# Eight-step inverse roots of a windowed-attention stack: vector ops rewritten as reductions over column pairs, and a new order of the work

## The edit

The roots' eight steps work on a buffer of eight columns for each root. Multiplications and additions of two operands become a `tensor_reduce` (product or sum) over neighbouring columns; the factor 0.25 of the last step becomes a reciprocal written to four columns and a sum of five, so that the result is four times the root, and the constants of the rotary tables (8.0 and 1 to 2.0 and 0.25) and layer norm's gamma (times 0.25, on GpSimd, once) take the factor back. The floor and the epsilon are put in memory once and taken in by a reduction with max or sum. Layer norm's two roots of a pair ride along as two more columns in the chain of one unit (unit 2(m+2)+1); the last ones, with no unit left, go alone. The guess stays a `tensor_scalar`. The order of the work on all engines is new, with the loop's turns from -1 to 16 in place of -1 to 20; the diff below shows VectorE's order whole and leaves out that of the others.

```diff
-def root_step(dve, bufs, x, floor, plus, i):
-
-    arg, y, t = bufs
-    if i == 0:
-        return dve.tensor_scalar(arg, x, floor, plus, ALU.max, ALU.add)
+def root_step(dve, work, rn, i):
+
+
     if i == 1:
-        return dve.tensor_scalar(y.bitcast(I32), arg.bitcast(I32), -0.5, RSQRT_GUESS, ALU.mult, ALU.add)
-    if i == 2 or i == 5:
-        return dve.tensor_tensor(t, arg, y, ALU.mult)
-    if i == 3 or i == 6:
-        return dve.reciprocal(t, t)
+        return dve.tensor_scalar(work[:, :, 0].bitcast(I32), work[:, :, 1].bitcast(I32), -0.5, RSQRT_GUESS,
+                                 ALU.mult, ALU.add)
+    if i == 2:
+        return dve.tensor_reduce(work[:, :, 3], work[:, :, 0:2], AX.X, ALU.mult)
+    if i == 3:
+        return dve.reciprocal(work[:, :, 3], work[:, :, 3])
     if i == 4:
-        return dve.tensor_tensor(y, y, t, ALU.add)
-    return dve.scalar_tensor_tensor(y, y, 0.25, t, ALU.mult, ALU.add)
+        return dve.tensor_reduce(work[:, :, 2], work[:, :, 0:4:3], AX.X, ALU.add)
+    if i == 5:
+        return dve.tensor_reduce(work[:, :, 7], work[:, :, 1:3], AX.X, ALU.mult)
+    if i == 6:
+        return dve.reciprocal(work[:, :, 3:7], work[:, :, 7:8].broadcast_to([P, work.shape[1], 4]))
+    return dve.tensor_reduce(rn, work[:, :, 2:7], AX.X, ALU.add)
 
 
...
-    ss = sb("ss", [P, 2, 2 * FH])
-    rn_arg = sb("rn_arg", [P, 2 * FH])
-    rn = sb("rn", [P, 2, 2 * FH])
-    rn_t = sb("rn_t", [P, 2 * FH])
+    ss = sb("ss", [P, 2, 2 * FH, 2])
+    root = sb("root", [P, 2 * FH + NB, 8])
+    rn = sb("rn", [P, 2, 2 * FH + NB])
...
-    mv = sb("mv", [P, 2, NB, 2])
-    ln_arg = sb("ln_arg", [P, NB])
-    ln_r = sb("ln_r", [P, 2, NB])
-    ln_t = sb("ln_t", [P, NB])
+    mv = sb("mv", [P, 2, NB, 3])
...
-    PAIRS = range(-1, 21)
+    def rooted_pair(n):
+
+        m = (n - 1) // NB - 2
+        return m if n % NB == 1 and 0 <= m < M else None
+
+    def root_steps(n):
+
+        return ROOT_STEPS * min(n, U) + sum(rooted_pair(i) is not None for i in range(min(n, U))) \
+            + ROOT_STEPS * sum(rooted_pair(i) is not None for i in range(U, n))
+
+    PAIRS = range(-1, 17)
...
+            for l in layers:
+
+                nc.gpsimd.tensor_scalar(l.gb[:, 0:1], l.gb[:, 0:1], 0.25, None, ALU.mult).then_inc(gamma_scaled, 1)
+            pool.wait_ge(gamma_scaled, DEPTH)
 
...
+            nc.vector.memset(ss[:], 1e-24).then_inc(floors_set, 1)
+            nc.vector.memset(mv[:], EPS).then_inc(floors_set, 1)
...
-                nc.vector.tensor_reduce(ss[:, n % 2, 0:FH], heads(q_sq[:]), AX.X, ALU.add).then_inc(q_summed, 1)
+                nc.vector.tensor_reduce(ss[:, n % 2, 0:FH, 0], heads(q_sq[:]), AX.X, ALU.add).then_inc(q_summed, 1)
...
-                nc.vector.tensor_reduce(ss[:, n % 2, FH:2 * FH], heads(k_sq[:]), AX.X, ALU.add).then_inc(k_summed, 1)
+                nc.vector.tensor_reduce(ss[:, n % 2, FH:2 * FH, 0], heads(k_sq[:]), AX.X, ALU.add).then_inc(k_summed, 1)
...
             def invert_norms(n, i):
                 if not 0 <= n < U:
                     return
-                if i:
-                    dve.wait_ge(rn_stepped, ROOT_STEPS * n + i)
-                else:
+                m = rooted_pair(n)
+                g = 2 * FH + NB if m is not None else 2 * FH
+                if i == 0:
                     dve.wait_ge(q_summed, n + 1)
                     dve.wait_ge(k_summed, n + 1)
-                if i == 1 and n >= 2:
+                    nc.vector.tensor_reduce(root[:, 0:2 * FH, 1], ss[:, n % 2], AX.X, ALU.max).then_inc(rn_stepped, 1)
+                    if m is not None:
+                        dve.wait_ge(stats_done, 2 * m + 2)
+                        nc.vector.tensor_reduce(root[:, 2 * FH:g, 1], mv[:, m % 2, :, 1:3], AX.X, ALU.add)\
+                            .then_inc(rn_stepped, 1)
+                    return
+                dve.wait_ge(rn_stepped, root_steps(n + 1) - ROOT_STEPS + i)
+                if i == ROOT_STEPS - 1 and n >= 2:
 
                     dve.wait_ge(q_scaled, n - 1)
-                root_step(nc.vector, (rn_arg[:], rn[:, n % 2, :], rn_t[:]), ss[:, n % 2, :], 1e-24, 0.0, i)\
-                    .then_inc(rn_stepped, 1)
+                root_step(nc.vector, root[:, 0:g, :], rn[:, n % 2, 0:g], i).then_inc(rn_stepped, 1)
+
+            def invert_deviations(m):
+                n = NB * (m + 2) + 1
+                if not 0 <= m < M or n < U:
+                    return
+                cols = slice(2 * FH, 2 * FH + NB)
+                dve.wait_ge(stats_done, 2 * m + 2)
+                nc.vector.tensor_reduce(root[:, cols, 1], mv[:, m % 2, :, 1:3], AX.X, ALU.add).then_inc(rn_stepped, 1)
+                for i in range(1, ROOT_STEPS):
+                    dve.wait_ge(rn_stepped, root_steps(n + 1) - ROOT_STEPS + i)
+                    root_step(nc.vector, root[:, cols, :], rn[:, n % 2, cols], i).then_inc(rn_stepped, 1)
 
...
-                    ins = nc.vector.bn_aggr(mv[:, r, i, :], stats[:, r, i, :])
+                    ins = nc.vector.bn_aggr(mv[:, r, i, 0:2], stats[:, r, i, :])
                 ins.then_inc(stats_done, 1)
-
-            def invert_deviations(m, i):
-                if not 0 <= m < M:
-                    return
-                if i:
-                    dve.wait_ge(ln_stepped, ROOT_STEPS * m + i)
-                else:
-                    dve.wait_ge(stats_done, 2 * m + 2)
-                root_step(nc.vector, (ln_arg[:], ln_r[:, m % 2, :], ln_t[:]), mv[:, m % 2, :, 1], 0.0, EPS, i)\
-                    .then_inc(ln_stepped, 1)
 
             def normalise(m):
                 if not 0 <= m < M:
                     return
                 t, r = NB * m % TILES, m % 2
-                dve.wait_ge(ln_stepped, ROOT_STEPS * (m + 1))
+                n = NB * (m + 2) + 1
+                dve.wait_ge(rn_stepped, root_steps(n + 1))
                 if m >= 2:
                     dve.wait_ge(xs_turned, m - 1)
                 for i in range(NB):
                     ins = nc.vector.tensor_scalar(xs[:, r, i, :], XH[:, t + i, :], mv[:, r, i, 0:1],
-                                                  ln_r[:, r, i:i + 1], ALU.subtract, ALU.mult)
+                                                  rn[:, n % 2, 2 * FH + i:2 * FH + i + 1], ALU.subtract, ALU.mult)
                 ins.then_inc(xs_ready, 1)
 
...
             for K in PAIRS:
-                sum_queries(2 * K - 2)
-                add_attention(2 * K - 5)
-                sum_keys(2 * K - 2)
-                invert_norms(2 * K - 2, 0)
-                scale_keys(2 * K - 3)
-                take_probs(2 * K - 4, 0)
-                gated(K - 4, 0)
-                invert_sums(2 * K - 4, 1)
-                split_tokens(2 * K - 1)
                 statistics(K - 3)
-                invert_norms(2 * K - 2, 1)
-                invert_deviations(K - 3, 0)
-                gated(K - 4, 1)
+                invert_norms(2 * K - 2, 7)
                 gated(K - 4, 2)
-                invert_deviations(K - 3, 1)
                 bias(2 * K - 3, 0)
+                bias(2 * K - 3, 1)
                 take_probs(2 * K - 4, 1)
-                invert_norms(2 * K - 2, 2)
-                invert_deviations(K - 3, 2)
-                for i in range(3, 8):
-                    invert_norms(2 * K - 2, i)
-                invert_deviations(K - 3, 3)
+                invert_sums(2 * K - 3, 0)
                 scale_keys(2 * K - 2)
-                bias(2 * K - 3, 1)
-                invert_sums(2 * K - 3, 0)
+                invert_deviations(K - 3)
+                sine_keys(2 * K - 1)
                 sine_queries(2 * K - 1)
-                sine_keys(2 * K - 1)
-                invert_deviations(K - 3, 4)
+                sum_queries(2 * K - 1)
                 invert_sums(2 * K - 3, 1)
-                invert_deviations(K - 3, 5)
                 add_mlp(K - 4)
-                sum_queries(2 * K - 1)
                 sum_keys(2 * K - 1)
-                invert_deviations(K - 3, 6)
+                take_probs(2 * K - 3, 0)
                 invert_norms(2 * K - 1, 0)
-                take_probs(2 * K - 3, 0)
                 split_tokens(2 * K)
                 bias(2 * K - 2, 0)
+                bias(2 * K - 2, 1)
+                for i in range(1, 3):
+                    invert_norms(2 * K - 1, i)
                 take_probs(2 * K - 3, 1)
-                invert_norms(2 * K - 1, 1)
-                invert_deviations(K - 3, 7)
-                for i in range(2, 4):
+                invert_norms(2 * K - 1, 3)
+                invert_sums(2 * K - 2, 0)
+                for i in range(4, 7):
                     invert_norms(2 * K - 1, i)
+                add_attention(2 * K - 4)
+                invert_norms(2 * K - 1, 7)
                 normalise(K - 3)
-                invert_norms(2 * K - 1, 4)
-                invert_sums(2 * K - 2, 0)
-                invert_norms(2 * K - 1, 5)
-                add_attention(2 * K - 4)
+                scale_keys(2 * K - 1)
```

(106 more changed lines are left out.)

1 line of the change is left out of this document (removed).

## What the kernel has to compute

```python
def l2norm(t):
    return t / jnp.clip(jnp.linalg.norm(t, axis=-1, keepdims=True), 1e-12)
...
h = shift_token(x)
q, k, v = jnp.split(h @ wqkv, 3, axis=-1)        # 8 heads of 64
q = l2norm(q) * qs
k = l2norm(k) * ksc
q, k = rotary_xpos(q, k)
o = local_attention(q, k, v)                     # window 64, q times 8.0, softmax
x = x + o @ wo
h = shift_token(x)
mu, var = h.mean(-1, keepdims=True), h.var(-1, keepdims=True)
h = (h - mu) / jnp.sqrt(var + 1e-05) * lg + lb
a, g = jnp.split(h @ w1 + b1, 2, axis=-1)
x = x + a * jax.nn.gelu(g, approximate=False) @ w2 + b2
```

## Where the time went without the edit

| what | value |
|---|---|
| times of three runs | 497.78, 499.72, 542.58 us (median 499.72) |
| profiled execution | 496.03 us; span on its slowest core 494.2 us |
| spans of the 8 cores | 491.5 to 494.2 us, granted TensorE clock 0.948 to 0.958 |
| busy in the span | PE 423.0, VectorE (DVE) 351.7, ScalarE (ACT) 324.5, GpSimd (POOL) 143.9 us |
| instructions | PE 3032, DVE 1217, ACT 841, POOL 131 |
| second stage | from about 275 us to the end |

### Its profile

How to read it: one execution, slowest core, us unless ns; L and a number is a source line. 1 busy time by engine, 2 the same in 40 slices (tenths; PEclk the granted TensorE clock), 3 DMA queues, 4 the chain that set the end, 5 groups by cost and what they waited for, 6 DMA issues and landing times. The chain is left out here.

```text
span 494.2 us, 9510 instructions; the slowest of 8 cores (491.5 to 494.2 us)
## 1 busy us (share of the span) xinstructions
PE 423.0 (86%) x3032; PEld 263.9 (53%) x3032; DVE 351.7 (71%) x1217; ACT 324.5 (66%) x841; POOL 143.9 (29%) x131
## 2 busy tenths in 40 slices
PE   0999999999999999999994859679696969887765
PEld 0335544544455545544563537567575757676554
DVE  3266666566655575687728778998999998999642
ACT  2586866676676675777502458578787877787731
POOL 0000031000000000000004576776767675767400
PEclk9999999999999999999997578989999999898997
DMA  7102222111001110111000110202020202020110
GB/s 210 45 24 53 74 56 57 52 51 28 8 25 44 43 45 1 43 43 45 23 22 0 41 25 3 55 1 44 2 45 1 55 1 56 2 44 3 22 33 21
DMA packets 22017, 17.87 MB, mean 36 GB/s; under 512 B 11300, under 2 KB 16336, under 8 KB 21968
## 3 DMA queue, kind: packets, MB, share of 16 engines
q1 hardware_dynamic: 21968, 17.26, 13.6%
HBM read 11.94 MB, written 0.59 MB: 25 GB/s over the span
## 5 line engine op out<-in xcount | busy, mean ns | idle before, releaser
L409 ACT ACTIVATE prob<-biased,negmax 128x512 f32<-128x512 f32 x128 | 91.5, 715 | 46.3 <-DVE negmax L478 46.1
L478 DVE CUSTOM_DVE_ANT_0 biased<-sc_ps,dist 128x512 f32<-128x512 f32 x128 | 81.1, 687 | 36.5 <-PE sc_ps L238 36.5
L249 PEld LDWEIGHTS pt_ps<-ident,prob 128*128 128x128 f32 x512 | 57.0, 141 | 43.3 <-issue 22.3
L488 DVE COPY PT<-pt_ps 128x512 f32<-128x512 f32 x64 | 44.2, 691 | 49.9 <-PE pt_ps L249 49.8
L249 PE MATMUL pt_ps<-ident,prob 128*128 128x128 f32 x512 | 68.7, 277 | 1.3 <-ACT PT L417 1.3
L1182 ACT ACTIVATE w_prob<-w_biased,w_negmax 128x128 f32<-128x128 f32 x128 | 50.1, 395 | 23.7 <-DVE w_negmax L1279 23.6
L238 PE MATMUL sc_ps<-kT,qT 64*128 64x512 f32 x256 | 64.7, 617 | 0.0
L266 PE MATMUL o_ps<-PT,V 128*64 128x512 f32 x256 | 62.2, 605 | 0.0
L776 POOL MEMSET w_kT<- 128x512 f32 x1 | 0.5, 524 | 186.2 <-POOLq L170 186.2
L417 ACT ACTIVATE PT<-pt_ps 128x512 f32<-128x512 f32 x64 | 38.1, 595 | 22.0 <-PE pt_ps L249 21.9
L827 POOL TENSOR_TENSOR w_prob<-w_prob,w_rinv 128x512 f32<-128x512 f32 x32 | 33.3, 1040 | 21.9 <-DVE w_rinv L1288 21.0
(11 more groups left out here) (155 smaller groups left out, 908.2 us busy)
## 6 DMA issues: line engine op xcount, KB each, us to landing
Rs<-r_rows SPq DMA_DIRECT2D x32, 128.0 KB, 3.1
w_V_even<-w_V SPq DMA_DIRECT2D x28, 128.0 KB, 2.3
thirds<-in_L_ffn_wqkv_dram SPq DMA_DIRECT2D x6, 256.0 KB, 3.2
r_rows<-rinvT SPq DMA_DIRECT2D x64, 1.0 KB
l_rope<-in_c_rope_dram SPq DMA_DIRECT2D x2, 512.0 KB, 5.0
l_w<-in_L_ffn_w_dram SPq DMA_DIRECT2D x2, 341.0 KB
X<-in_x_dram SPq DMA_DIRECT2D x2, 256.0 KB, 3.2
wqkv<-in_L_attn_Wq_dram SPq DMA_DIRECT2D x1, 512.0 KB, 5.7
```

The costliest lines, as they stand in the source:

```text
L249: ins = nc.tensor.transpose(pt_ps[:, h, q * P:(q + 1) * P], prob[:, g % 2, NT * h + q, k * P:(k + 1) * P], ident[:])
L409: nc.scalar.activation(prob[:, g % 2, i, :], biased[:, n % BIASED, :], ACT.Exp, bias=negmax[:, n:n + 1], scale=-1.0, accum_out=sums[:, g, ...
L478: nc.vector.tensor_tensor_reduce(out=biased[:, n % BIASED, :], in0=sc_ps[:, n % SC_BANKS, :], in1=dist[:, c:c + S], scale=slope(head), sca ...
L488: nc.vector.tensor_copy(PT[:, 1, n % PTN, :], pt_ps[:, 1, :]).then_inc(pt_copied[1], 1)
```

## Timing with the edit

The kernel now needs 1.3% less time.

The kernel after took 492.14 us (median of four executions, 491.10 to 493.19) against 499.11 us before (median of four, 497.78 to 542.58). The ratio is 0.987, with a 95% interval of 0.983 to 0.991: faster by 1.3%, clearly, but by less than half of what was forecast (483 us, 3.2%).

What follows compares the result with a forecast made beforehand. VectorE was taken to set the pace. Savings of 12.6 and 8 us, less 6.4 and perhaps 1 us, gave about 13 us net; with a few us from the new order, 498 us became 483 us, range 470 to 494 us.

Steps and rivals of the forecast that it cites:

- That VectorE sets the pace, at 23.80 us of 25: In a steady 25 us stretch VectorE is busy 23.80 us, against ScalarE 20.81, TensorE 20.23 and GpSimd 17.23 us.
- That small instructions of the kinds tensor_scalar and tensor_tensor are held up by GpSimd, and reductions and reciprocals are not: In the root steps: 16 columns of tensor_scalar take 610 ns, a two-column addition 896 ns, a 512-column reduction 674 ns.
- That the change takes 13 us off VectorE net: Over the kernel, 12.6 us from small steps and 8 us from layer norm's steps, less 6.4 and perhaps 1 us.
- the sum: VectorE's savings: step 0 5.8 us, products 1.6, layer norm's addition 5.2, its shared steps 8; costs 6.4 and perhaps 1.
- the bound of 250 ns: Upper bound taken for a free small VectorE instruction, from the reciprocal of 16 columns.
- the 0.4 us of the estimate: The last reciprocal, with 72 columns in place of 16, was estimated to cost 0.4 us x 16 = 6.4 us.
- its way to no gain: GpSimd holds up key scaling and guess instead, and dependent steps set the pace: 496 us; chance of within 2% 0.22.
- That most of what VectorE loses reaches the end: Of about 13 us off VectorE, not all need reach the end, as its load per pair comes near ScalarE's.
- That the order adds a few microseconds: An order fitted to the shorter chains should take back a few us of waits and of the pipeline's ends.

## Looking back

### Why the prediction was wrong

**The main cause.** The forecast took what VectorE saves for time that the kernel saves, with TensorE's clock left as it was. The runs showed two things in the way. First, GpSimd holds up VectorE's scaling of the keys and of layer norm's input, which gives back 13.7 us of the 25.2 us saved in the root steps. Second, once VectorE's part is shorter, the length of a turn of the loop hangs on TensorE's clock, which is at its lower level for a part of many turns. The clock's weight shows most plainly with the new operations alone in the old order: that kernel took 498.9 us against 498.0 us of the kernel before beside it, and with 16 transposes without use in TensorE's wait it took 489.7 us, its turn 22.9 in place of 24.6 us in the mean. In the measured kernel both together cost about 4 of the 9 us that are missing (492.1 us, and 488.1 us with the two scalings put later and TensorE kept busy); the other 5 us no run gave back.

**That VectorE sets the pace, at 23.80 us of 25.** Right for the steady turns of the kernel before, and shown: its steady turns take 24.2 to 24.4 us at clock 0.92 as at 1.00, and 24.3 us with TensorE kept busy. It did not stay so once VectorE was relieved.

**That small instructions of the kinds tensor_scalar and tensor_tensor are held up by GpSimd, and reductions and reciprocals are not.** Right. No line of reductions in the root chain has a mean over 215 ns in the kernel after, and with the old kinds put back in the new order the products went to 565 ns. The Trainium skill has the rule (GPSIMD Engine Reference, Key points: the interfaces to SBUF are shared with VectorE, with contention for instructions in a two-port mode or with two SBUF inputs), and SBUF — State Buffer, Who interferes with whom, adds that on trn2 a `tensor_reduce` never contends. By that rule, the traces agree.

**That the change takes 13 us off VectorE net.** This was the first step to fail. The roots gave more than forecast, 60.2 to 35.0 us. Of that, 6.9 us came from the first guess at the root, for which the sum had no term of its own: it stayed a `tensor_scalar`, but fell from 9.9 to 3.0 us in the new order, while it stayed at 10.0 us with the new operations in the old order. Small instructions that nothing holds up also took less than the bound of 250 ns, mostly 150 to 190 ns in the new chain. The wider reciprocal cost 0.3 us more each, near the 0.4 us of the estimate. But the sum held every other instruction fixed. Layer norm's scaling and the key scaling, both with operands in SBUF alone, grew by 13.7 us. The prediction had named the key scaling and the guess, as its way to no gain, and gave neither a term in the sum; the guess went the other way. Added up over its groups, VectorE fell from 223.4 to 210.7 us, so the 13 us nearly came out, but by luck: two errors that cancel. And that sum counts overlapping instructions twice. The time in which VectorE was busy fell by only 6.8 us (187.7 to 180.9 us).

**That most of what VectorE loses reaches the end.** This is the step that failed most. It had no term for TensorE's clock, though 8 of 32 turns of the kernel before already had the lower clock for a part. The operations alone took the roots from 60.2 to 47.3 us and the time did not move (ratio 1.001). TensorE waited 2.76 us in place of 2.31 us, ran at the lower clock behind that in 31 of 32 turns, and a turn stayed at 24.6 us in the mean. That the clock took the gain is shown, as TensorE kept busy brought it back. The Trainium skill (TensorE: Matmul & The Clock Gate, What's actually happening) says of this clock that "the default state is throttled, and activity releases the throttle". The runs agree: with activity without use, all 32 turns measured in each version were at the full level. At full clock, too, not all that VectorE loses reaches the end: when the two scalings were put later, VectorE was busy for 1.6 us less in a turn and the turn became 0.5 us shorter, with VectorE waiting for ScalarE for 1.5 us of it.

**That the order adds a few microseconds.** Not so at full clock: with TensorE kept busy, the new operations take 489.7 us in the old order and in the new one. The new order with the old operations was slower than the kernel before by 1.9%. Without the filling the order is worth the 6.8 us from 498.9 to 492.1 us, since with it 21 of 32 turns keep the clock and in the old order 1 of 32. It splits TensorE's longest wait of 2.76 us into one of 1.40 and one of 0.78 us; that this is why the clock holds more often is not shown, as the kernel before kept it in 24 of 32 turns with waits of 2.3 to 2.6 us in one piece.

**How the gap of about 9 us to the forecast divides.** In the kernel after, the clock costs 0.4 us a turn (24.0 us in the mean against 23.6 us with TensorE kept busy) and the place of the two scalings 0.5 us (23.6 against 23.1 us with the two scalings later and TensorE kept busy). In whole times that is 492.1, 489.7 and 488.1 us; the 95% intervals of neighbours overlap, so neither step is clear in whole times by itself, but both together are (2.2% under the kernel before, where the kernel after is 1.3% under). The remaining 5 us to 483 us are not accounted for by any run. What is known of them is that the few microseconds forecast for the order did not show at full clock, and that VectorE's busy time fell by 6.8 us and not by 13.

**The measured gain itself.** It can be found in the profiled executions. The mean over the cores of the first four turns together is 98.5 us before and 95.9 us after, the first addition of an MLP result comes 1.2 us earlier, and the three turns at the end take 0.8 us less: 4.6 us, and the mean span of the cores fell by 4.5 us (493.2 to 488.6 us).

What stays open, beside those 5 us, is what exactly makes the clock fall: with the operations alone a wait of 2.72 us was once followed by full clock and the next, of 2.73 us, was not.

### What to carry to other kernels

When work is taken off the engine that sets the pace, ask two things before adding up: which instruction comes next to the other engine's long ones, and where TensorE will now stand still. Compare turns of the loop at full clock with turns at a lower one; if they differ in length, the clock is on the path, and the change should be judged at full clock as well. A few transposes without use in TensorE's longest wait are a cheap test of that, and here a gain as well.

### What the runs showed of the hardware that was not expected

- An engine given more work made the whole faster: 1.8 us of matmuls without use in each turn took 9 us off the kernel with the operations alone (498.9 to 489.7 us), as the granted clock of its turns, 0.89 to 0.93 in 31 of 32, rose to 1.00 in all.
- Whether TensorE's clock matters depends on the other engines: with VectorE at its limit the turn was 24.3 us at 0.92 and at 1.00; with VectorE relieved it was 24.4 and 22.9 us.
- Two VectorE instructions of 128 columns, 0.51 us together when free, took 2.29 us under two of GpSimd's, and the next behind them 1.55 us in place of 0.68 us.
- GpSimd takes 790 ns for the scaling of 128 columns that VectorE does in about 340 ns when it is free and in 1057 ns (median) when it is held up; but with it moved there the kernel took 11.5 us more (492.1 to 503.6 us). TensorE's idle time before the transposes that need it grew from 9.7 to 20.2 us, and fewer turns kept the clock (7 of 32 against 21).
